# A product moved from PSUM to SBUF and issued one step earlier, and a second PSUM bank for the gate product

**Profiler page.** The page is one execution under the profiler, slowest core; times in us unless marked ns, Lnnn a source line. Parts: engine busy times, 40 slices in busy tenths (PEclk is TensorE's granted clock), DMA queues, the critical chain, the costliest instruction groups (busy, mean ns, idle before and its releaser), DMA issues. The chain is left out here.

```text
span 751.1 us, 12908 instructions
## 1 busy us (share of the span) xinstructions
PE 605.1 (81%) x3364; PEld 449.4 (60%) x3364; DVE 605.7 (81%) x1094; ACT 352.0 (47%) x794; POOL 451.6 (60%) x344
## 2 busy tenths in 40 slices
PE   0579667664998898987989889798988988989950
PEld 0456222343776677765777667676767766776840
DVE  6997899858798999898898999888999899954210
ACT  1225558842245544464443654435554365345420
POOL 0751000041476878768786686876768678787774
PEclk9999889957999999999999999999999999999995
DMA  9898374177889989889697998979989899656633
GB/s 259 303 317 288 118 219 131 50 208 233 248 202 198 242 202 254 209 199 262 153 270 173 237 251 186 260 162 226 235 195 262 189 226 242 166 108 134 168 58 31
DMA packets 102909, 151.55 MB, mean 202 GB/s; under 512 B 16738, under 2 KB 62932, under 8 KB 96980
## 3 DMA queue, kind: packets, MB, share of 16 engines
q1 hardware_dynamic: 64212, 118.45, 52.4%
q0 software_dynamic: 34048, 24.24, 23.6%
q10 hardware_dynamic: 4608, 8.39, 3.1%
HBM read 115.10 MB, written 40.13 MB: 207 GB/s over the span
## 5 line engine op out<-in xcount | busy, mean ns | idle before, releaser
L578 POOL DMA_INDIRECT out_rows<-y_rows,tokens_out x144 | 236.2, 1640 | 58.8 <-issue 44.9
L566 POOL DMA_INDIRECT slot_rows<-xn_dram,tokens_in x152 | 162.8, 1071 | 159.5 <-issue 133.6
L725 ACT ACTIVATE gated<-psum,bias_cur 128x512 f32<-128x512 f32 x144 | 98.6, 684 | 232.1 <-PE psum L1184 230.9
L1182 PE MATMUL psum<-xs_hi,w_cur 128*128 128x512 f32 x288 | 130.9, 455 | 53.2 <-ACT gated L725 38.2
L1078 DVE TENSOR_TENSOR_SCAN state<-decay,psum 128x512 f32<-128x512 f32 x128 | 155.5, 1215 | 9.8 <-DVE decay L1056 2.5
L1049 DVE SCALAR_TENSOR_TENSOR hidden<-psum,bias_cur,gated 128x512 f32<-128x512 f32 x144 | 106.2, 737 | 63.4 <-ACT gated L725 55.1
L1332 PE MATMUL psum<-w_cur,hidden 128*128 128x128 f32 x1152 | 154.6, 288 | 0.0
L1332 PEld LDWEIGHTS psum<-w_cur,hidden 128*128 128x128 f32 x1152 | 146.6, 199 | 1.3
L1182 PEld LDWEIGHTS psum<-xs_hi,w_cur 128*128 128x128 f32 x288 | 56.2, 195 | 109.7 <-issue 56.5
L1184 PE MATMUL psum<-xs_hi,w_cur 128*128 128x512 f32 x288 | 118.8, 412 | 0.0
L1183 PE MATMUL psum<-xs_lo,w_cur 128*128 128x512 f32 x288 | 118.5, 411 | 0.0
(11 more groups left out here) (151 smaller groups left out, 797.6 us busy)
## 6 DMA issues: line engine op xcount, KB each, us to landing
w_cur<-w_dram SPq DMA_DIRECT2D x37, 1024.0 KB, 7.5
v_wide<-v_dram SPq DMA_DIRECT2D x128, 256.0 KB, 5.8
w_cur<-in_w SPq DMA_DIRECT2D x37, 256.0 KB
w_dram<-w_cur SPq DMA_DIRECT2D x8, 1024.0 KB, 4.9
xn_dram<-xn_all SPq DMA_DIRECT2D x16, 272.0 KB, 5.0
xn_all<-in_x SPq DMA_DIRECT2D x16, 256.0 KB, 5.2
w_raw<-in_w SPq DMA_DIRECT2D x16, 256.0 KB, 5.3
out_rows<-in_x SPq DMA_DIRECT2D x8, 512.0 KB, 8.9
```

What stands on the lines that cost most here:

```text
L566: pool.indirect_dma_start(slot_rows[:, q, s], None, xn_dram, bass.IndirectOffsetOnAxis(tokens_in[:, q, s:s + 1], 0)).then_inc(rows_in[q], 16)
L578: pool.indirect_dma_start(out, bass.IndirectOffsetOnAxis(tokens_out[:, q, s:s + 1], 0), y_rows[:, q, s], None, compute_op=ALU.add).then_in ...
L725: act.activation(gated[:, c % 2], g_ps[c][:, :], ACT.Silu, bias=bias_cur[:, q, HC + c:HC + c + 1]).then_inc(gated_ready, 1)
L1182: pe.matmul(out_ps, w_h, x_h, start=True, stop=False)
```

**Starting point.**

| what | value |
|---|---|
| median of three runs | 750.0 us (745.68 to 752.79) |
| profiled execution | 752.79 us, its span 751.1 us |
| TensorE busy | 605.1 us (81%) |
| VectorE busy | 605.7 us (81%) |
| ScalarE busy | 352.0 us (47%) |
| GpSimd busy | 451.6 us (60%) |
| `g` and `h` first matmul (L1182), idle before, for the gate's activation (L725) | 38.2 us |
| scan (L1078) | 128 of 1215 ns, 155.5 us |
| kv multiply (L1069) | 128 of 691 ns, 88.5 us |
| query multiply (L1087) | 128 of 685 ns, 87.6 us |
| hidden multiply (L1049) | 144 of 737 ns, 106.2 us |

**Computes.**

```python
xn = layernorm(x)                                   # [32, 256, 128]
# attention: 16 heads of 8; S is 8x8 per head
q, k, v = silu(xn @ Wq.T), silu(xn @ Wk.T), silu(xn @ Wv.T)
k = k / norm(k)                                     # per head
f = log_sigmoid(xn @ Wf.T)
S_t = exp(f_t) * S_(t-1) + k_t (outer) v_t          # per head, over the 256 steps
o_t = q_t @ S_t
attn = (layernorm_of(o * sigmoid(xn @ Wg1.T @ Wg2.T)) * ln_w) @ Wo.T
# experts: 8, each token goes to its top 2, weights by softmax
h = xn @ W0[e] + b0[e]; g = silu(xn @ W1[e] + b1[e]) # 128 -> 512
ffn = sum over the 2 experts of weight * ((h * g) @ W2[e] + b2[e])
return x + attn + ffn
```

**Change tried.**

`kv` becomes a tile in SBUF with two buffers, so the scan reads both of its inputs from SBUF. The product for step v+1 is issued ahead of the scan of step v (before: behind the scan and `hide`), and waits only for the scan of two products back. PSUM bank 2, now free, becomes the second bank of `g`; the `g` product waits for the activation of the chunk before the last, not of the last.

```diff
-        g_ps, h_ps = [bank[0]] * HC, [bank[1 + 2 * (c % 2)] for c in range(HC)]
-        kv_ps = bank[2]
+        g_ps, h_ps = ([bank[2 * (c % 2) + i] for c in range(HC)] for i in range(2))
...
+        kv = sb("kv", [P, 2, UNIT], to=late)
...
             def kv_product(u, par, v):
...
-                wait(dve, state_ready, at)
-                dve.tensor_tensor(kv_ps[:, :], v_wide[:, v], k_cur[:, par], mul).then_inc(kv_ready, 1)
+                wait(dve, state_ready, at - 1)
+                dve.tensor_tensor(kv[:, v % 2], v_wide[:, v], k_cur[:, par], mul).then_inc(kv_ready, 1)
...
             def scan(u, par, v):
...
-                dve.tensor_tensor_scan(state[:, v % 2], decay[:, par], kv_ps[:, :], 0.0, mul, add
+                dve.tensor_tensor_scan(state[:, v % 2], decay[:, par], kv[:, v % 2], 0.0, mul, add
                                        ).then_inc(state_ready, 1)
...
                     if full:
+                        if v + 1 < HD:
+                            kv_product(u, par, v + 1)
+                        elif more:
+                            kv_product(u + 1, 1 - par, 0)
                         scan(u, par, v)
                     if c == 1:
                         bias_here(u, q)
                     block_part(2 * u + q, q, c, first and q == 0)
-                    if full:
-                        if v + 1 < HD:
-                            kv_product(u, par, v + 1)
-                        elif more:
-                            kv_product(u + 1, 1 - par, 0)
...
-                for i, out_ps, freed, count, signal in ((1, g_ps[c], gated_ready, n, g_done),
-                                                        (0, h_ps[c], hidden_ready, n - 1, h_done)):
+                for i, out_ps, freed, signal in ((1, g_ps[c], gated_ready, g_done), (0, h_ps[c], hidden_ready, h_done)):
                     first = HID * i + P * c
-                    wait(pe, freed, count)
+                    wait(pe, freed, n - 1)
```

**After the run.** New time over old: 1.0472, so slower.

| | before | after |
|---|---|---|
| median | 748.52 us (745.68 to 752.79) | 792.29 us (789.4 to 795.74) |
| ratio, with 95% interval | | 1.0472 (1.0414 to 1.0532) |
| span of the profiled execution | 751.1 us | 786.4 us |
| GpSimd busy | 451.6 us | 488.6 us |

What follows compares the result with a forecast made beforehand. The prediction took GpSimd's chain of gathers and scatters to bound the kernel: 750 us, plus 50 more lost beside VectorE, less 5 of waits regained, gives 795 us, range 739 to 825.

Steps and rivals of the forecast that it cites:

- GpSimd as the pace: In the main loop GpSimd hardly waits for other engines, about 31 us a unit; the last 60 us also run at its pace.
- The scan will block: With both inputs in SBUF the scan holds up GpSimd's gathers and scatters; if it does not, the time is 744 us.
- The size: In the loop, the 24 us that gathers and scatters lose becomes about 96, less a slower loop's spreading: estimated 50 us more.
- the forecast 45: Net change of the whole kernel: 50 us more lost by gathers and scatters, less 5 regained from GpSimd's waits.
- The square law: Mean delay of gathers and scatters goes by the square of VectorE's blocked stretch, 1.2 to about 2.4 us: 4 x 24 us.
- The relief of the other engines: Most of TensorE's 38.2 us waiting for the gate's activation and VectorE's some 20 us can go, outside GpSimd's chain.

**Why the prediction was right, and which of its steps missed.**

**The cause, outright.** The kernel is slower because GpSimd sets the pace of its loop and each of its gathers and scatters that starts beside a VectorE instruction with both inputs in SBUF is held, most often until that one instruction ends. The change moved the scan's second input from PSUM to SBUF and so made the longest VectorE instruction (1.22 us, 128 of them) one of that kind. From 210 to 690 us the gathers and scatters lose 57.0 us after the change and 22.2 before; the spans differ by 35.3 us. Those that started beside a scan lost nothing before (58 of them) and 39 us after (76). With that placement alone, all else as before, the kernel was 1.032 times as long as before (1.021 to 1.043), of the whole change's 1.047. The new order has a price too: with it, one gate bank and the scan reading PSUM, the ratio was 1.026.

**GpSimd as the pace.** The prediction said that GpSimd hardly waits for the others in the loop, and that time taken from TensorE and VectorE would not show. This held, narrowly. GpSimd's busy time over the loop rose by 35.9 us and the span by 35.3. Over six kernels that all keep the scatters (before; new order with the scan reading PSUM; old order with the placement and the second bank; placement alone; new order and placement with one bank; after) the time that gathers and scatters lose is 22.2, 33.3, 46.6, 52.6, 52.9 and 57.0 us, and the span 751.1, 763.2, 775.1, 779.5, 776.4 and 786.4. Without the scatters the kernel before still needed 30.73 us a unit, where it took 31.1 with them (the gates of the attention's output start at 211.4 and 678.0 us, 15 units apart). The compute engines were less than half a microsecond a unit behind GpSimd as the limit, and the prediction did not see how close they were.

**The scan will block.** It was read from one stretch in which three multiplies held a gather for 2.61 us and a scan with an input in PSUM held none. That stretch could hardly show it: the held gather only ran on under the scan, and the next one began at 259.45, as the scan ended at 259.46. The step came out right all the same: starts beside the scan cost 0.00 us each before (58 of them) and 0.52 after (76). In a pair of kernels that differ in the scan's second input alone (old numbers of a PSUM bank, or the product in SBUF), PSUM gave 767.32 us and SBUF 780.44. The Trainium skill, SBUF — State Buffer, section Who interferes with whom, says that a VectorE instruction with two SBUF inputs contends with a GpSimd instruction that reads SBUF; the trace agrees, with 0.00 us for the scan with one input in PSUM and 0.52 with both in SBUF. The same section infers that a `tensor_tensor` does not hold up the making of DMA descriptors, since it takes only the read side; here, in the kernel before, the gathers and scatters that start beside the kv, query and key multiplies are 0.23 to 0.51 us longer in the mean, so for these indirect ones the measurement decides otherwise, whatever part of their work it is that waits.

**The size.** The prediction took the mean delay to go by the square of the blocked stretch, 1.2 to 2.4 us, four times 24 us, cut down by judgement to 50 us more. The step that missed is this one. By the same reckoning from the tail's durations, gathers and scatters lose (1185 - 970) ns x 120 + (1854 - 1578) ns x 124 = 60 us after, for 24 before: 36 more, a factor of 2.5. That the medians moved by 43.8 us, as near to the forecast 45 as they did, is partly luck: the profiled executions differ by 35.3.

The square law takes a start as falling anywhere and as waiting for the end of the whole unbroken stretch. The traces show otherwise. After the change 31 held gathers and scatters had begun beside a multiply with another such instruction directly behind it, and 27 of them were let go at the end of that one multiply; before it was 30 of 33. So a blocked stretch of 2.4 us was never the unit, and each instruction counts by itself. An estimate on that footing, from rows of the kernel before: 58 starts beside a scan of 1.22 us, held half of it each, are 35 us. The 34.8 us that were found are 39 us more beside the scan and 4 us less elsewhere, so the closeness of this estimate is partly luck as well.

Where the starts fall depends on the rhythm of both engines. With the new order, one gate bank and the scan's input in PSUM, 54 starts met the query multiply, for 34 before, and the kernel took 767.32 us for 749.4, though no scan held anything. The order has a price of its own that the prediction had only as part of the stretch's length, and the parts do not add up: placement alone 1.032, placement with the new order 1.043, placement with the second gate bank 1.034, all three 1.047. These ratios have intervals of half a per cent to one per cent, so the share of the bank, 0.1 to 0.4%, is not settled.

**The relief of the other engines.** The prediction put most of 38.2 us of TensorE's waits and about 20 us of VectorE's as removable, though off the path. They were not removable: with the scatters left out of both kernels, so that GpSimd waits for the others, 723.65 us became 718.73, a gain of 4.9 us that two executions each do not settle. TensorE's 33.4 us of waiting for the gate's activation went, and 44.0 us of waiting for the hidden multiply came; VectorE's wait for TensorE ahead of the output gate rose from 5.1 to 13.4 us. The new order puts the kv product as well as the scan ahead of the hidden multiply. That this is why was argued from the order and the waits, and not tried by itself.

**What to carry to other kernels.**

Where GpSimd issues indirect DMAs back to back, look at how long they are beside a busy VectorE and beside an idle one; if they differ and GpSimd does not wait for anybody, time that a VectorE instruction with both inputs in SBUF holds it for is on the path, even where VectorE itself is not. Here one of the scan's inputs in PSUM was worth 13 us between two kernels that differ in it alone, and the bank that it takes, given to the gate product, brought nothing that could be measured. To size such a loss, count the starts beside each instruction rather than stretches of instructions. A wait that names one engine is worth its length only if the engines behind it have slack: in this loop TensorE and VectorE are both busy some 90% of the time, and 33 us of one wait went while 44 us of another came.

**What the runs showed of the hardware.**

- A VectorE instruction with two SBUF inputs delays a GpSimd gather or scatter that starts while it runs; with one of them in PSUM it does not (0.47 and 0.01 us in the mean beside the scan, in two kernels that differ in that alone). The destination of the result made no difference (beside the kv multiply, 0.26 us with the product in PSUM and 0.25 in SBUF, in kernels that differ in the order as well).
- The delay falls at the start of GpSimd's instruction: the held scatter of 403.42 us ends 1.52 us after the scan gave way to the next instruction. One that has begun runs on under the VectorE instruction: in the kernel after, 62 began beside something else and were still running when such an instruction began, and none was more than 0.09 us longer.
- VectorE itself was not slowed: the scan took 1215 ns in the mean with its input in PSUM (before) and 1216 in SBUF (after).
- The attention's add, a direct DMA from GpSimd's queue with no list of rows, was never lengthened, though 17 of the 32 began beside a VectorE instruction with both inputs in SBUF. All its 16 instances before, then all 16 after (shortest, median, longest in ns):

```profile
L586 POOL DMA_DIRECT2D out_rows<-attn x16: 1384/1388/1409, 239.5 to 733.8; - x16
```

```profile
L586 POOL DMA_DIRECT2D out_rows<-attn x16: 1384/1389/1408, 242.5 to 768.9; - x16
```

  It would fit if the reading of the row numbers from SBUF were what is held; no run here varied that, so it is not shown.
